# A transformer block on one core: token blocks laid out in DRAM by column tiles, with interleaved tokens and double-buffered token sums

**Profile.** The page is one execution under the profiler, slowest core; times in us unless marked ns, Lnnn a source line. Parts: engine busy times, 40 slices in busy tenths (PEclk is TensorE's granted clock), DMA queues, the critical chain, the costliest instruction groups (busy, mean ns, idle before and its releaser), DMA issues.

```text
span 1743.7 us, 20699 instructions
## 1 busy us (share of the span) xinstructions
PE 1653.9 (95%) x7576; PEld 1370.5 (79%) x7576; DVE 1113.3 (64%) x1637; ACT 623.6 (36%) x1125; POOL 481.0 (28%) x409
## 2 busy tenths in 40 slices
PE   7999999899999999999997899689999999996997
PEld 6888887777888888888886787468888888885886
DVE  7864888777765666666563867345655555643666
ACT  3323343336323333333363543222232332343551
POOL 3231554443354434543110104211211111200003
PEclk9999999999999999999999999889999999998999
DMA  7552565767454554545795664444444544576772
GB/s 280 193 191 87 193 210 173 219 187 269 166 180 150 193 183 167 163 139 166 257 338 164 191 198 155 157 148 143 135 141 148 174 136 141 182 251 193 227 238 97
DMA packets 165651, 319.21 MB, mean 183 GB/s; under 512 B 12848, under 2 KB 45744, under 8 KB 162608
## 3 DMA queue, kind: packets, MB, share of 16 engines
q1 hardware_dynamic: 165552, 317.91, 55.1%
HBM read 214.30 MB, written 103.56 MB: 182 GB/s over the span
## 4 chain that ended last, share of the span: by engine, by line
PE 82%; DMA 7%; DVE 5%; SPq 2%; issue 2%; POOL 2%; ACT 0%; DVEq 0%; POOLq 0%; ACTq 0%
PE ps L347 25%; PE ps L349 25%; PE ps L348 25%; DMA w_raw<-hsp_dram 3%; PE ps L1964 2%; PE ps L1860 1%; PE ps L1909 1%; DMA first_a<-xq_dram 1%; PE ps L1965 1%; SPq L542 1%; DMA out<-y_all 1%; PE ps L1910 1%; SPq L565 1%; DMA xs_dram<-first_a 1%; DVE y_all L1780 1%
## 5 line engine op out<-in xcount | busy, mean ns | idle before, releaser
L1323 DVE TENSOR_TENSOR slots<-w_raw,slots 128x512 fp32r<-128x512 f32 x500 | 402.8, 827 | 322.1 <-ACT slots L1132 321.9
L347 PE MATMUL ps<-xc,slots 128*128 128x512 f32 x1208 | 473.1, 392 | 26.1 <-issue 15.5
L1132 ACT CAST slots<-w_raw 128x512 fp32r<-128x512 f32 x504 | 301.4, 621 | 511.1 <-PE ps L349 466.4
L348 PE MATMUL ps<-xc,slots 128*128 128x512 f32 x1208 | 471.8, 391 | 0.0
L349 PE MATMUL ps<-xc,slots 128*128 128x512 f32 x1208 | 471.6, 390 | 0.0
L347 PEld LDWEIGHTS ps<-xc,slots 128*128 128x128 f32 x1208 | 227.8, 189 | 74.4 <-issue 16.4
L349 PEld LDWEIGHTS ps<-xc,slots 128*128 128x128 f32 x1208 | 227.8, 189 | 47.7
L348 PEld LDWEIGHTS ps<-xc,slots 128*128 128x128 f32 x1208 | 227.9, 189 | 47.2
L347 PE MATMUL ps<-slots 128*128 128x512 f32 x572 | 224.3, 392 | 28.9 <-DVE slots L1323 28.9
L348 PE MATMUL ps<-slots 128*128 128x512 f32 x572 | 223.6, 391 | 0.0
L349 PE MATMUL ps<-slots 128*128 128x512 f32 x572 | 223.5, 391 | 0.0
(11 more groups left out here) (184 smaller groups left out, 2359.2 us busy)
## 6 DMA issues: line engine op xcount, KB each, us to landing
w_raw<-hsp_dram SPq DMA_DIRECT2D x154, 256.0 KB, 4.0
hsp_dram<-hs SPq DMA_DIRECT2D x20, 1792.0 KB, 8.3
w_raw<-wffn SPq DMA_DIRECT2D x134, 256.0 KB, 3.6
w_raw<-wffn SPq DMA_DIRECT2D x58, 512.0 KB, 6.1
w_raw<-wdt_dram SPq DMA_DIRECT2D x88, 256.0 KB, 3.9
wgt_dram<-tt SPq DMA_DIRECT2D x21, 1024.0 KB, 8.3
w_raw<-wgt_dram SPq DMA_DIRECT2D x84, 256.0 KB, 2.8
xc_raw<-xq_dram SPq DMA_DIRECT2D x9, 1024.0 KB, 6.0
```

Source lines behind the costliest of these rows:

```text
L347: pe.matmul(dst, stat(HIGH), mov(HIGH), start=first, stop=False, skip_group_check=reread)
L348: pe.matmul(dst, stat(HIGH), mov(LOW), start=False, stop=False, skip_group_check=reread)
L1132: act.copy(operand(n, HIGH), source(n)).then_inc(w_high, 1)
L1323: return dve.tensor_tensor(dst, src, high.bitcast(F32), ALU.subtract)
```

**Old kernel.**

- median of three runs: 1746.72 us (1746.01 to 1748.37)
- the profiled execution's own time: 1745.5 us
- its span: 1743.7 us
- mean granted TensorE clock: 0.979 of full speed
- PE busy: 1653.9 us (95% of the span), 7576 matmuls
- DVE, ACT, POOL busy: 1113.3, 623.6 and 481.0 us
- DMA: 319.21 MB, mean 183 GB/s; 165651 packets, 12848 under 512 B, 45744 under 2 KB

**Task.**

```python
x = x + layernorm(attention(layernorm(x)))        # one head, q, k, v of 256 features, then Wo to 1024
x = x + layernorm((silu(xn @ W_gate.T) * (xn @ W_up.T)) @ W_down.T)   # xn = layernorm(x), F = 2752
```

**Modification.** The place of a token in a block becomes `128*a + 4*j + u`: the four tiles are the fastest index. `x1_blocks` writes its 32x32 transposes with a stride of four floats. In DRAM a block is laid out as [partition, column tile a, feature group k, 128 tokens], so that a column tile of a partition is one run of 2 KB; `store_cols`, `load_first`, `store_first_sums` and `store_late` move such runs, and a load of a whole `xc_raw` is four DMAs, one for each k, whose runs in DRAM are 512 B (before: one DMA with runs of 8 KB). `column_rows` becomes [32 rows][4 tiles]. `store_out` is two DMAs, one for each half of the features. The pieces for the sums are double-buffered: the odd ones lie in `tt`, so that the weight sums of pair 0, which stood there, are loaded again (`load_sums(0)`), and ACT waits for that. `first_sums` is split in two and moved behind `sum_x1`; the second half, `more_first_sums`, and the store come one step later. `store_cols` moves ahead of the down weights' stores. `x1n` is written in its first half alone, after the tile before is transposed (a wait of DVE for itself).

```diff
-    x_cols = at("x_cols", 176, [KC, P // SQ, TPB, SQ])
+    x_cols = at("x_cols", 176, [2, P // SQ, KH, SQ, TPB])
-    xq_dram = nc.dram_tensor("xq_dram", [PASSES, 2, 2, P, KH, BLOCK], F32)
-    xs_dram = nc.dram_tensor("xs_dram", [4, P, KH, BLOCK], F32)
+    xq_dram = nc.dram_tensor("xq_dram", [PASSES, 2, 2, P, TPB, KH, P], F32)
+    xs_dram = nc.dram_tensor("xs_dram", [4, P, TPB, KH, P], F32)
+    def first_part(i, n):
+        if i % 2:
+            return tt[:, n, :].rearrange("p (k t) -> p k t", k=KH)
+        return (first_a1, first_a2)[n // 2][:, n % 2, :, :]
...
+            def load_sums(p):
+                sp.dma_start(tt[:], wgt_dram[:, p, :, :].rearrange("q p n -> p q n")).then_inc(t01_loaded, 16)
...
-                        sp.dma_start(xq_dram[b // 2, b % 2, g, :, :, cols(a)].rearrange(
-                                         "(b j) k n -> j k b n", j=SQ),
-                                     x_cols[a * SQ:(a + 1) * SQ, KH * g:KH * g + KH, :, :, :].rearrange(
-                                         "j k b u i -> j k b (u i)")).then_inc(xq_stored, 16)
+                        sp.dma_start(xq_dram[b // 2, b % 2, g, :, a, :, :].rearrange("(b j) k n -> j b (k n)", j=SQ),
+                                     x_cols[a * SQ:(a + 1) * SQ, g, :, :, :, :].rearrange(
+                                         "j b k i u -> j b (k i u)")).then_inc(xq_stored, 16)
...
+            def load_columns(slot, part):
+                for k in range(KH):
+                    sp.dma_start(xc_raw[slot][:, k, :].rearrange("p (a n) -> p a n", a=TPB),
+                                 part[:, :, k, :]).then_inc(xc_loaded[slot], 16)
...
             def load_first(i):
-                sp.wait_ge(xq_stored, 256)
-                if i > 0:
-                    sp.wait_ge(xs_stored, 64 * i)
+                if i == 0:
+                    sp.wait_ge(xq_stored, 256)
+                elif i == 1:
+                    sp.wait_ge(wgt_stored, 48)
+                else:
+                    sp.wait_ge(xs_stored, 64 * (i - 1))
...
+                if t >= 6 and t % TPB == 2:
+                    store_cols(t // TPB - 1)
+                if SUMS < t < SUMS + TPB:
+                    store_first_sums(t - SUMS - 1)
                 if t == TILES - 1:
                     sp.wait_ge(q_low, TILES)
                     load_xc(0, A11, 0, 0)
+                    store_first_sums(TPB - 1)
                     sp.wait_ge(s_ready, 4 * TILES)
...
                     load_first_sum(S1)
+                    load_sums(0)
                     load_first_sum(S3)
                     load_first_sum(S2)
-                if t >= 6 and t % TPB == 2:
-                    store_cols(t // TPB - 1)
-                if SUMS <= t < SUMS + TPB:
-                    store_first_sums(t - SUMS)
...
             def column_rows(dram, block, i):
                 rows = dram[block * BLOCK:(block + 1) * BLOCK, :]
-                if block == BLOCKS - 1:
-                    return rows[i * P:(i + 1) * P, :]
-                return rows.rearrange("(u a j) c -> a u j c", u=TPB, j=SQ)[i]
+                return rows.rearrange("(u a i) c -> a i u c", u=TPB, i=SQ)[i]
...
-                rows = column_rows(out, 2 * P_ + T, i)
-                sp.dma_start(rows.rearrange("p (h n) -> p h n" if 2 * P_ + T == BLOCKS - 1
-                                            else "u j (h n) -> u j h n", h=HALF),
-                             y_all[:, 2 * T:2 * T + 2, i, :]).then_inc(out_stored, 16)
+                for h in range(HALF):
+                    sp.dma_start(column_rows(out, 2 * P_ + T, i)[:, :, cols(h, BANK)],
+                                 y_all[:, 2 * T + h, i, :]).then_inc(out_stored, 16)
...
                 if t == TILES - 1:
+                    more_first_sums(TPB - 1)
                     for n in range(POOL_LOWS):
                         pool_low(n)
...
+                if SUMS < t < SUMS + TPB:
+                    more_first_sums(t - SUMS - 1)
+                rstd(norm_a, t - 2, 0)
+                sum_x1(t - 2)
                 if SUMS <= t < SUMS + TPB:
                     first_sums(t - SUMS)
-                rstd(norm_a, t - 2, 0)
-                sum_x1(t - 2)
...
-                    elif p == 1:
-                        act.wait_ge(t1_loaded, 16)
+                    elif p < 2:
+                        act.wait_ge(t01_loaded, 16 * p + 16)
...
-                dve.transpose(x_cols[:, :, :, u % TPB, :].rearrange("p k b i -> p (k b) i"),
-                              x1n[:, u % 2, :].rearrange("p (m i) -> p m i", i=SQ)).then_inc(cols_ready, 1)
+                dve.transpose(x_cols[:, :, :, :, :, u % TPB].rearrange("p g b k i -> p g k b i"),
+                              x1n[:, 0, :].rearrange("p (g k b i) -> p g k b i", g=2, k=KH, i=SQ)
+                              ).then_inc(cols_ready, 1)
```

More of the change, by code:

```diff
@@ L317, in transformer_block @@
     xq_ready, xq_evicted, xq_stored = sem("xq_ready"), sem("xq_evicted"), sem("xq_stored")
[L318 removed]
+    xp_loaded = [sem("xp_loaded0"), sem("xp_loaded1")]
+    xs_done, xs_stored, t01_loaded = sem("xs_done"), sem("xs_stored"), sem("t01_loaded")
     wdt_ready, wdt_stored = sem("wdt_ready"), sem("wdt_stored")
@@ L550, in store_late @@
                     sp.wait_ge(xq_stored, 32 * (LNT + i))
-                sp.dma_start(xq_dram[1, 1, g, :, :, cols(i)], tile).then_inc(xq_stored, 16)
+                sp.dma_start(xq_dram[1, 1, g, :, i, :, :], tile).then_inc(xq_stored, 16)
+            def load_columns(slot, part):
+                for k in range(KH):
+                    sp.dma_start(xc_raw[slot][:, k, :].rearrange("p (a n) -> p a n", a=TPB),
+                                 part[:, :, k, :]).then_inc(xc_loaded[slot], 16)
             def load_xc(P_, slot, block, g):
-                sp.dma_start(xc_raw[slot][:], xq_dram[P_, block, g]).then_inc(xc_loaded[slot], 16)
+                load_columns(slot, xq_dram[P_, block, g])
             def load_first_sum(slot):
-                sp.dma_start(xc_raw[slot][:], xs_dram[(S1, S2, S3, S4).index(slot)]).then_inc(xc_loaded[slot], 16)
+                load_columns(slot, xs_dram[(S1, S2, S3, S4).index(slot)])
             def load_first(i):
-                sp.wait_ge(xq_stored, 256)
-                if i > 0:
-                    sp.wait_ge(xs_stored, 64 * i)
-                for block, tile in enumerate((first_a1, first_a2)):
-                    for g in range(2):
-                        sp.dma_start(tile[:, g, :, :], xq_dram[0, block, g, :, :, cols(i)]).then_inc(xp_loaded, 16)
+                if i == 0:
[4 more added lines that the diff above has]
+                    sp.wait_ge(xs_stored, 64 * (i - 1))
+                for n in range(4):
+                    sp.dma_start(first_part(i, n), xq_dram[0, n // 2, n % 2, :, i, :, :]).then_inc(xp_loaded[i % 2], 16)
             def store_first_sums(i):
                 sp.wait_ge(xs_done, 4 * i + 4)
-                for j, part in enumerate((first_a2[:, 1], first_a1[:, 0], first_a2[:, 0], first_a1[:, 1])):
-                    sp.dma_start(xs_dram[j, :, :, cols(i)], part).then_inc(xs_stored, 16)
+                for j, n in enumerate((3, 0, 2, 1)):
+                    sp.dma_start(xs_dram[j, :, i, :, :], first_part(i, n)).then_inc(xs_stored, 16)
             load_residual(0)
@@ L623, in _ @@
             sp.wait_ge(w_low, pair_last(0, 0, T_OF) + 1)
-            sp.dma_start(tt[:], wgt_dram[:, 1, :, :].rearrange("q p n -> p q n")).then_inc(t1_loaded, 16)
+            load_sums(1)
             def spill(P_, k):
@@ L985, in _ @@
             clear_rest(0)
+            pool.wait_ge(xs_stored, 64 * TPB)
             pair_sums(2, between=TILES - 2)
@@ L1543, in sum_s1 @@
                 if h == 0:
-                    dve.wait_ge(xc_loaded[S2], 32)
-                    dve.wait_ge(xc_loaded[A22], 32)
+                    dve.wait_ge(xc_loaded[S2], 128)
+                    dve.wait_ge(xc_loaded[A22], 128)
                 dve.tensor_tensor(piece(xc_raw[S1], h), piece(xc_raw[S2], h), piece(xc_raw[A22], h),
```

29 lines of the change are left out of this document (15 added, 14 removed).

**Effect.** The kernel now needs 3.7% less time.

The change made the kernel faster: 1681.87 us (median of 5 runs, 1680.63 to 1684.63) against 1746.72 us for the kernel before, a ratio of 0.9631 with a 95% interval of 0.9617 to 0.9645. The predicted time was 1681.8 us. The profiled execution took 1683.33 us with a span of 1681.5 us.

A forecast was written before the change was run, and what follows sets the result against it. PE, busy 95%, was held in a few long stretches by residual and result transfers on four of sixteen DMA engines. 65.0 + 17.4 - 7.5 - 10 = 64.9 us gained, forecasting 1681.8 us; own range 1671 to 1693, overall 1662 to 1702.

The forecast's parts named there:

- The DRAM row order: Transfers of `res` and `out`: outer DRAM count 4 becomes 32, so all engines work; 65.0 us gained (bounds 45 and 70).
- The three stretches: 940 to 980, 1080 to 1160 and 1560 to 1600 us: missing matmuls cost 17.6 + 31.7 + 14.7 = 64.0 us.
- The end: Last block's stores, queued behind 2.1 MB at a quarter of the rate: 3 us gained (bounds 0 and 6).
- Attention's gain, 17.4 us: Nine steps from 251.60 to 412.80 us lose their waits for sums and a store: 17.4 us (bounds 10 and 17.4).
- The strided transposes: Attention, DVE: 12 transposes, each nothing to 1.3 us longer; slack covers nearly all, so no cost taken.
- ACT's wait at the end, 7.5 us: End of attention: ACT waits for `xs_stored`, 6.5 us (bounds 0 and 8), plus 1 us for the lower clock.
- The reload of `tt`, 10 us: Before the last `o_sum`: `tt` loads behind S1; PE stands 8 us, lower clock 2 (bounds 4 and 13).
- The other edits: nothing: Slower `xc_raw` loads in pass 0's down products, SP's extra issues and earlier `store_cols` are hidden: no cost, at most 1 us.
- The waits do not come: Rival: the new waits at the end of attention stay away; 1664.3 us, chance 0.12.
- Pass 1's start stays bound: Rival: DVE keeps half of the 31.7 us there, and strided transposes cost 2 us; 1698 us, chance 0.13.
- The rate hangs on where the rows lie: Rival: the rows' place in DRAM sets the quarter share, so the 64.0 us stay; 1759 us, chance 0.04.
- the change evens out: Rival: row order changes nothing and the two halves of attention cancel; 1746.8 us, chance 0.03.

The follow-up runs named there:

- The first experiment: Kernel before, with only the transfers of `res` and `out` (but for the last tiles' stores) each cut into four of 32 rows, same places: 1681.43 us, ratio 0.9627.
- the best version: Changed kernel with even and odd sums' stores on separate semaphores and `tt` reloaded before A22, once the odd sets are stored: 1667.95 us, ratio 0.9548.
- the version with both edits: Changed kernel with even and odd sums' stores on separate semaphores and `tt` reloaded before SP waits for `v`: 1670.48 us, ratio 0.9567.

**Why the prediction was right, point by point.**

The median was predicted to 0.1 us. That closeness is luck: the terms below miss by up to 3.4 us each, both ways, and the rest is scatter. The mechanism and the places were right.

- **The DRAM row order was the cause; 65.0 us was 3 to 4 too small.** The three stretches gained their 64.0 us but for 0.7: the first holds 175 matmuls where 178 or 179 stand in full, the second holds 354 with PE busy for all its 80.00 us, the third is full. The 2 us that I held back for DVE and POOL at the start of pass 1 were not lost, although DVE is busy there for 39.65 of 40 us (1040 to 1080 us). The end gave 4.9 us, not 3: from DVE's last instruction to the end of the span are now 1681.5 - 1679.1 = 2.4 us, where it was 1743.7 - 1736.4 = 7.3. That makes 68.2. Two other ways agree. The first experiment's 65.1 us and the 3.6 that its own cut loses are 68.7. And behind the last tile's transposes 1319.5 us became 1254.6: 64.9 less, with 3.4 lost again at the first product (below), which is 68.3.

```profile
1668.60 10.84 SPq L802 DMA_DIRECT2D out<-y_all  x8
...
1677.66 1.42 DVE L1858 SCALAR_TENSOR_TENSOR y_all<-y_all,norm_y_rstd,last_res 128x512 f32<-128x512 f32 x2 [0.82 <-ACT y_all L1318]
```

- **The mechanism**, the outer count and not the rows' place, is shown from both sides: 65.1 us gained with the rows where they were, 39.8 given back with the rows where they are now.
- **Attention's gain, 17.4 us, was right.** The eight steps from 251.60 to 391.64 took 140.0 us and now take 127.5, and the next goes from 21.2 to the 16.3 that I count for it undisturbed: 12.5 + 4.9. In four of the kernels that step less its stall is 16.4 us.
- **The strided transposes cost the steps nothing, as taken.** Their price is 0.81 us, between my bounds of 0 and 1.3. The Trainium skill (Vector Engine (DVE) Microarchitecture Reference, section Measured stream behaviour on trn2, on the SBUF access granule) lists two rates for a destination that steps past adjacent words: 2.50 ns a column in steps of 24 words, and 1.71 in hops of 4 KiB. The prediction took the first, which would make 2.6 us of each, an estimate; measured in steps of four words are 2.06 us, 2.01 ns a column, so that the penalty is there and the figure taken was too high. What I did not see is the way through the last `x_cols` store into the first stall, up to 1.8 us in the trace.
- **ACT's wait at the end, 7.5 us: the place was right, the size only if the lower clock is left out.** ACT's wait was 8.73 us. The sum over the queues had said 8, and taking 6.5 instead went the wrong way. PE stood 7.1 us, and the step from 379.71 took 23.5 us instead of 16.3, 7.2 more. The lower clock behind the stall comes on top and falls into the next step:

```profile
404.00:408.00 4.00, 4.00 (x13) 3.43 (x14) 4.00 (x7) 3.27 (x6) 0.56 (x2) 0.50 0.54 207
```

  It costs some 2.4 us, half of the 4.9 us from 403.24 on, an estimate; 1 had been counted. A sentence of the reasoning was wrong too: that POOL's order is what the last store waits for. POOL is done at 388.2, the sums land 10 us later, and 3.7 of these go when A11 is put behind them.
- **The reload of `tt`, 10 us: the place was right, and a slip in the sum made it 2 too small.** Its parts were 3 us to issue S1, 6.3 to move, 2 to start and land. They make 11.3 us and not the "some 9" that the prediction went on with; 11.2 was measured. With 11.3 the prediction would have had PE stand for some 10 us, not 8 (9.8 measured), a term of 12 us and a time of some 1684. The clock's 2 us were right: 12% of the first 20 us behind the stall, 2.4 us (the row from 427 below). The last step as a whole became 12.3 us longer, inside the bounds of 4 to 13: 9.8 us of idling and 2.5 of the first stall's clock.
- **"The other edits: nothing" was wrong for the loads of `xc_raw`.** I looked at the down products, where they are indeed hidden: the first row below has 318 GB/s, above the 290 that I took, and PE is full. At the first product, where SP issues S1, S3 and S2 while ACT waits for them, they cost 2.2 us of matmuls without the attention part. In the changed kernel 163 matmuls stand in the 40 us from 427 where 178 stand in full, 3.4 us: 2.4 of them the second stall's clock, and 1 us the loads'.

```profile
885.00:900.00 15.00, 15.00 (x68) 12.43 (x67) 9.01 (x13) 8.88 (x15) 0.00 (x0) 1.00 1.06 318
...
427.00:447.00 20.00, 20.00 (x79) 16.39 (x80) 16.80 (x22) 13.11 (x18) 0.95 (x1) 0.88 0.60 183
...
447.00:467.00 20.00, 19.24 (x85) 15.44 (x84) 17.10 (x24) 7.76 (x14) 9.10 (x7) 1.00 0.24 89
```

- **The sum against the traces:** 68.2 + 17.4 - 7.2 - 12.3 - 3.4, less 0.6 by which attention begins later, is 62.1 us. The profiled executions differ by 1745.5 - 1683.3 = 62.2; my sum said 64.9. That the medians differ by 64.9 as well owes 2.7 us to where the two profiled executions lay in their scatter (1.2 us below the one median, 1.5 above the other).
- **The rivals.** "The waits do not come" was wrong; a kernel in which they nearly don't takes 1667.95 us, where I had worked out 1664.3. "Pass 1's start stays bound" was wrong: 354 matmuls in 80 us. "The rate hangs on where the rows lie" and "the change evens out" fell with the first experiment.

**What to carry to other kernels.**

Read the DMA share together with the rate: a share that is a simple fraction while transfers are waited for (0.25 here) is a reason to look at their outermost counts; here reordering them (the change) or cutting the transfers (the first experiment) was enough. Where queues are full, order the transfers by when their consumers need them, count each buffer on its own semaphore, and reckon a load behind a wait late by the wait, the issues ahead of it and all that is in flight. Add such a sum up twice: a slip of 2 us in one stood unseen behind a forecast that came true. Removing one stall uncovers the next late transfer: with the sums counted apart ACT waits for A11, with `tt` early PE waits for `xc`.

**What the runs showed of the hardware that was not expected.**

- **All engines busy is not the full rate.** Transfers that touch 32 partitions of SBUF at a time went at a share of 1.04 and 250 GB/s (the cut loads of `res`, 4 KB runs), those of 128 partitions at 0.99 and 381. The `x_cols` stores, 32 partitions each, went from 218 to only 245 GB/s although their runs in DRAM became 2 KB, and stayed at a share of 0.96. Whether it is the 32 partitions or the smaller size of each transfer (128 and 256 KB) that holds the rate down, no run tells apart:

```profile
376.00:382.00 6.00, 6.00 (x35) 5.01 (x35) 4.77 (x11) 1.43 (x3) 2.32 (x3) 1.00 0.96 245
```

- **A strided destination costs a transpose two thirds more,** 2.06 against 1.25 us for 128x1024, when the elements stand four words apart.
- **A short stall can cost more in clock than in idling.** In the best version PE stands idle for 2.4 us before 397.75, and the granted clock is 0.50 from there to about 404: some 3 us lost, an estimate from the windows. The mean clock of the 20 us around it is 0.83:

```profile
385.00:405.00 20.00, 17.56 (x87) 14.75 (x86) 12.09 (x21) 13.66 (x26) 8.00 (x8) 0.83 1.00 310
```

  The stall's length does not set this price. In the version with both edits 1.00 us of idling left the clock at 1.00, and 3.88 us cost some 1.7 us (0.63 from 412 to 414 and 0.52 from 414 to 416); the changed kernel's 7.1 and 9.8 us cost 2.4 each. Nor is it the same in each execution: the mean clock of the best version's profiled execution is 0.997, that of its other four 0.999 or 1.000.
